# A two-layer recurrent block on one core: the first layer's weights split in eight parts between the turns of the last chunks, the router's gates made in two halves of 16 tiles

## What was changed

ScalarE rounds the weights in eight parts, two behind each of the last four copies to `xT`, in place of all at once behind the eighth; GpSimd takes each part's remainder when it is rounded. The logits of tiles 0 to 15 go to one PSUM bank and those of tiles 16 to 31 to another, each half has its own signal, and every step of the gates, and their turning, is made once for each half. `GATE_BANK` orders the banks in which the gates are turned. `PIECES_X` goes from 5 to 6.

```diff
@@ -86,7 +86,7 @@
 POOL_SELECTS = "X"
 POOL_SPREADS = ""
 
-PIECES_X = 5
+PIECES_X = 6
 
 
 
@@ -373,6 +373,7 @@
 
 
         split = sem("split")
+        w1_rounded = sem("w1_rounded")
         up_done = sem("up_done")
         act_done = sem("act_done")
         gated = sem("gated")
@@ -460,6 +461,13 @@
                    (cols[:, :, :], A["cols1"]), (rw1[:, :], A["rw1"]), (b1[:, :], A["b1"]), (b2[:, :], A["b2"])]
         x_dram = A["x"].rearrange("(t p) d -> p t d", p=P)
 
+        W1_PARTS = 8
+
+        GATE_BANK = [0, 1, 3, 4, 5, 6, 7, 2]
+
+        def w1_part(n):
+            return slice(n * TILES0 * P // W1_PARTS, (n + 1) * TILES0 * P // W1_PARTS)
+
         with nc.Block(no_gpsimd_drain=True) as blk:
             @blk.sync
             def _(sp):
@@ -486,20 +494,25 @@
                     act.wait_ge(mi_full, q + 1)
                     nc.scalar.activation(xT[:, q * CH:(q + 1) * CH], ps[:, q % 2, :], ACT.Copy
                                          ).then_inc(xt_ready, 1)
-                act.wait_ge(stage_in[0], 16)
-                nc.scalar.activation(w1hi[:, :], raw[:, :], ACT.Copy).then_inc(split, 1)
+                    if q >= NCH - W1_PARTS // 2:
+                        act.wait_ge(stage_in[0], 16)
+                        for m in range(2):
+                            w = w1_part(2 * (q - NCH + W1_PARTS // 2) + m)
+                            nc.scalar.activation(w1hi[:, w], raw[:, w], ACT.Copy).then_inc(w1_rounded, 1)
                 act.wait_ge(first_in, 16 * len(first_weights))
                 act.wait_ge(w_in, 16 * len(weights))
                 nc.scalar.activation(ident16[:, :], ident[:, :], ACT.Copy)
                 nc.scalar.activation(causal16[:, :], cst[:, :], ACT.Copy)
                 for m in range(2):
                     nc.scalar.activation(cols_lo[:, m, :], cols[:, m, :], ACT.Copy, scale=parts[:, m:m + 1])
-                act.wait_ge(lg_dif, 1)
-                nc.scalar.activation(ex[:, :, :], dif[:, :, :], ACT.Exp).then_inc(lg_exp, 1)
-                act.wait_ge(split, 2)
+                for half in range(2):
+                    h = slice(half * NT // 2, (half + 1) * NT // 2)
+                    act.wait_ge(lg_dif, half + 1)
+                    nc.scalar.activation(ex[:, h, :], dif[:, h, :], ACT.Exp).then_inc(lg_exp, 1)
+                act.wait_ge(split, W1_PARTS)
                 for n in range(8):
                     act.wait_ge(turned, n + 1)
-                    last = nc.scalar.activation(gT[:, n * 512:(n + 1) * 512], ps[0:16, n, :], ACT.Copy)
+                    last = nc.scalar.activation(gT[:, n * 512:(n + 1) * 512], ps[0:16, GATE_BANK[n], :], ACT.Copy)
                 last.then_inc(kept, 1)
 
             @blk.gpsimd
@@ -522,9 +535,11 @@
                 nc.gpsimd.memset(top8[:, :, :, :, :], 0.0)
                 nc.gpsimd.memset(lg[:, :, NE0:NE0 + 5], MASKED).then_inc(consts, 1)
 
-                pool.wait_ge(split, 1)
-                nc.gpsimd.tensor_tensor(w1lo[:, :], raw[:, :], w1hi[:, :].bitcast(F32), ALU.subtract
-                                        ).then_inc(split, 1)
+                for n in range(W1_PARTS):
+                    pool.wait_ge(w1_rounded, n + 1)
+                    w = w1_part(n)
+                    nc.gpsimd.tensor_tensor(w1lo[:, w], raw[:, w], w1hi[:, w].bitcast(F32), ALU.subtract
+                                            ).then_inc(split, 1)
 
             @blk.vector
             def _(dve):
@@ -544,37 +559,40 @@
                         dve.wait_ge(mi_full, q - 1)
                     nc.vector.tensor_scalar(xn[:, q % 2, t % CT, :], xall[:, t, :], mv[:, t, 0:1],
                                             rstd[:, t:t + 1], ALU.subtract, ALU.mult).then_inc(xn_ready, 1)
-                dve.wait_ge(scored1, 1)
                 dve.wait_ge(consts, 2)
                 dve.wait_ge(first_in, 16 * len(first_weights))
-                nc.vector.tensor_tensor(lg[:, :, 0:NE0],
-                                        ps[:, 3, :].rearrange("p (t e) -> p t e", e=16)[:, :, 0:NE0],
-                                        gb0[:, :].unsqueeze(1).broadcast_to([P, NT, NE0]), ALU.add
-                                        ).then_inc(lg_ready, 1)
-                dve.wait_ge(lg_ready, 1)
-                for t in range(NT):
-                    nc.vector.max(l8[:, t, :], lg[:, t, :]).then_inc(lg_max, 1)
-                dve.wait_ge(lg_max, NT)
-                nc.vector.tensor_tensor(dif[:, :, :], lg[:, :, 0:NE0],
-                                        l8[:, :, 0:1].broadcast_to([P, NT, NE0]), ALU.subtract
-                                        ).then_inc(lg_dif, 1)
-                nc.vector.tensor_copy(rep[:, :, 0:3], l8[:, :, 0:3]).then_inc(lg_ready, 1)
-                dve.wait_ge(lg_ready, 2)
-                for t in range(NT):
-                    nc.vector.match_replace(lt[:, t, :], rep[:, t, :], lg[:, t, :], TAKEN).then_inc(lg_taken, 1)
-                dve.wait_ge(lg_exp, 1)
-                nc.vector.reduce_sum(ws[:, :], ex[:, :, :], AX_X).then_inc(route, 1)
-                dve.wait_ge(route, 1)
-                nc.vector.reciprocal(rw[:, :], ws[:, :]).then_inc(route, 1)
-                dve.wait_ge(route, 2)
-                dve.wait_ge(lg_taken, NT)
-                nc.vector.scalar_tensor_tensor(out=dif[:, :, :], in0=lt[:, :, 0:NE0], scalar=IS_TAKEN,
-                                               in1=ex[:, :, :], op0=ALU.is_lt, op1=ALU.mult
-                                               ).then_inc(route, 1)
-                dve.wait_ge(route, 3)
-                nc.vector.tensor_tensor(gates[:, :, 0:NE0], dif[:, :, :],
-                                        rw[:, :].unsqueeze(2).broadcast_to([P, NT, NE0]), ALU.mult
-                                        ).then_inc(route, 1)
+                for half in range(2):
+                    n0, n1 = half * NT // 2, (half + 1) * NT // 2
+                    h = slice(n0, n1)
+                    dve.wait_ge(scored1, half + 1)
+                    nc.vector.tensor_tensor(lg[:, h, 0:NE0],
+                                            ps[:, 3 - half, 0:NT // 2 * 16].rearrange("p (t e) -> p t e", e=16)[:, :, 0:NE0],
+                                            gb0[:, :].unsqueeze(1).broadcast_to([P, NT // 2, NE0]), ALU.add
+                                            ).then_inc(lg_ready, 1)
+                    dve.wait_ge(lg_ready, 2 * half + 1)
+                    for t in range(n0, n1):
+                        nc.vector.max(l8[:, t, :], lg[:, t, :]).then_inc(lg_max, 1)
+                    dve.wait_ge(lg_max, n1)
+                    nc.vector.tensor_tensor(dif[:, h, :], lg[:, h, 0:NE0],
+                                            l8[:, h, 0:1].broadcast_to([P, NT // 2, NE0]), ALU.subtract
+                                            ).then_inc(lg_dif, 1)
+                    nc.vector.tensor_copy(rep[:, h, 0:3], l8[:, h, 0:3]).then_inc(lg_ready, 1)
+                    dve.wait_ge(lg_ready, 2 * half + 2)
+                    for t in range(n0, n1):
+                        nc.vector.match_replace(lt[:, t, :], rep[:, t, :], lg[:, t, :], TAKEN).then_inc(lg_taken, 1)
+                    dve.wait_ge(lg_exp, half + 1)
+                    nc.vector.reduce_sum(ws[:, h], ex[:, h, :], AX_X).then_inc(route, 1)
+                    dve.wait_ge(route, 4 * half + 1)
+                    nc.vector.reciprocal(rw[:, h], ws[:, h]).then_inc(route, 1)
+                    dve.wait_ge(route, 4 * half + 2)
+                    dve.wait_ge(lg_taken, n1)
+                    nc.vector.scalar_tensor_tensor(out=dif[:, h, :], in0=lt[:, h, 0:NE0], scalar=IS_TAKEN,
+                                                   in1=ex[:, h, :], op0=ALU.is_lt, op1=ALU.mult
+                                                   ).then_inc(route, 1)
+                    dve.wait_ge(route, 4 * half + 3)
+                    nc.vector.tensor_tensor(gates[:, h, 0:NE0], dif[:, h, :],
+                                            rw[:, h].unsqueeze(2).broadcast_to([P, NT // 2, NE0]), ALU.mult
+                                            ).then_inc(route, 1)
 
             @blk.tensor
             def _(pe):
@@ -593,13 +611,16 @@
 
                         pe.wait_ge(xt_ready, q - 1)
                         for t in range((q - 2) * CT, (q - 1) * CT):
-                            last = nc.tensor.matmul(ps[:, 3, t * 16:t * 16 + NE0], xT[:, t * P:(t + 1) * P],
+                            half, m = divmod(t, NT // 2)
+                            last = nc.tensor.matmul(ps[:, 3 - half, m * 16:m * 16 + NE0], xT[:, t * P:(t + 1) * P],
                                                     gw0[:, :], start=True, stop=True)
-                last.then_inc(scored1, 1)
-                pe.wait_ge(route, 4)
+                        if q - 1 in (NCH // 2, NCH):
+                            last.then_inc(scored1, 1)
                 pe.wait_ge(consts, 2)
                 for t in range(NT):
```

(4 more changed lines are left out.)

## The computation

```python
xn = _layernorm(x)
s = _L0_attn_ref(xn, Wq, Wk, Wv)                        # 16 heads of 8
# _L0_ffn_ref(xn):
shared_enc = _expert_stack(x, sW1, sb1, sW2, sb2).sum(0)   # 128 -> 512 -> 128
weights = softmax(x @ gW + gb)                              # 15 experts
topv, topi = top_k(weights, 3)
gated = (one_hot(topi, 15) * topv[..., None]).sum(-2)
router_enc = einsum(_expert_stack(x, rW1, rb1, rW2, rb2), gated)
x = x + s * silu(shared_enc + router_enc + xn)
# layer 1: causal attention that keeps the 32 best scores of a row,
# and 8 experts of 512, of which a token takes two
x = x + attn1(layernorm(x)) * silu(moe1(layernorm(x)))
```

## Baseline

| | |
|---|---|
| median of three runs | 1944.22 us |
| the profiled execution's own time | 1949.71 us |
| its span | 1947.6 us |
| busy, share of the span | TensorE 82%, VectorE 73%, ScalarE 70%, GpSimd 47% |
| granted TensorE clock, mean | 0.904 |
| the head, from the span's start to the main part's first work | 69.6 us |

### Profiler output for the unedited kernel

One profiled execution on the slowest core, in us unless ns is written; L12 is line 12 of the kernel. 1 busy time (PEld: TensorE's weight loads), 2 busy tenths in 40 slices (PEclk: granted clock), 3 DMA queues, 4 the chain that ended last, 5 costly groups with the idle time before them and its releaser, 6 DMA issues.

```text
span 1947.6 us, 35797 instructions
## 1 busy us (share of the span) xinstructions
PE 1598.7 (82%) x11102; PEld 1052.2 (54%) x11102; DVE 1426.6 (73%) x6603; ACT 1353.7 (70%) x2652; POOL 912.0 (47%) x851
## 2 busy tenths in 40 slices
PE   4699998988998898898899899767989888897333
PEld 4455555655655655655565555554656566665222
DVE  5214879977987888887897887887867676769464
ACT  2356877876876887886787787536887778786433
POOL 2351742652562482381372365123554555555673
PEclk9999999999999999999999899857999999997555
DMA  4231121121130130220121112001222222210111
GB/s 160 56 129 34 54 94 29 51 102 24 41 118 18 40 114 12 50 100 32 40 66 76 29 51 102 5 12 55 77 71 66 76 66 77 72 61 29 37 47 30
DMA packets 42911, 116.89 MB, mean 60 GB/s; under 512 B 7426, under 2 KB 16403, under 8 KB 41939
## 3 DMA queue, kind: packets, MB, share of 16 engines
q1 hardware_dynamic: 27312, 74.87, 11.6%
q0 software_dynamic: 12928, 38.55, 6.2%
q10 hardware_dynamic: 2482, 1.19, 0.2%
HBM read 102.00 MB, written 46.66 MB: 76 GB/s over the span
## 4 chain that ended last, share of the span: by engine, by line
PE 38%; DVE 17%; ACT 15%; issue 13%; POOL 12%; DMA 0%; ACTq 0%; DVEq 0%; POOLq 0%
PE ps L821 6%; PE ps L809 6%; DVE xr L1352 5%; DVE top L1345 4%; DVE mx L1321 4%; ACT e L1138 4%; POOL w L1704 3%; POOL hb L1617 3%; PE ps L932 3%; PE ps L894 3%; PE ps L833 2%; PE ps L883 2%; PE ps L800 2%; POOL slots_x L1692 2%; PE ps L939 2%
## 5 line engine op out<-in xcount | busy, mean ns | idle before, releaser
L1617 POOL TENSOR_TENSOR hb<-hb,gate 128x512 f32<-128x512 f32 x240 | 309.5, 1299 | 235.3 <-ACT hb L1096 234.3
L1352 DVE MATCH_REPLACE8 xr<-top,xr 128x96 f32<-128x96 f32 (+6 forms) x1344 | 402.5, 307 | 0.0
L1345 DVE MAX8 top<-xr 128x8 f32<-128x96 f32 (+6 forms) x1344 | 355.8, 311 | 8.4 <-DVE att L1395 7.4
L809 PE MATMUL ps<-hb,w 128*128 128x512 f32 x544 | 280.6, 605 | 0.0
L1321 DVE TENSOR_REDUCE mx<-ps 128x2 f32<-128x512 f32 x256 | 164.1, 687 | 151.1 <-PE ps L883 147.2
L1741 POOL TENSOR_TENSOR q<-full,high 128x256 fp32r<-128x256 f32 x64 | 47.2, 737 | 417.8 <-ACT high L1193 414.1
L1359 DVE SCALAR_TENSOR_TENSOR e<-xr,e 128x448 f32<-128x448 f32 (+1 forms) x164 | 145.5, 887 | 123.7 <-ACT e L1138 120.8
L1096 ACT ACTIVATE hb<-ps,b 128x512 f32<-128x512 f32 x272 | 182.0, 683 | 55.8 <-PE ps L802 53.9
L903 PE MATMUL ps<-ident,e 128*128 128x128 f32 x768 | 134.6, 304 | 73.0 <-ACT pts L1159 54.0
L800 PE MATMUL ps<-xhi,w1hi 128*128 128x512 f32 x272 | 176.1, 648 | 16.7 <-ACT hb L1096 9.1
L1138 ACT ACTIVATE e<-ps,nm 128x32 f32<-128x32 f32 (+7 forms) x512 | 149.9, 386 | 7.8 <-DVE xr L1352 6.3
(11 more groups left out here) (245 smaller groups left out, 3722.4 us busy)
## 6 DMA issues: line engine op xcount, KB each, us to landing
gate<-gates_t SPq DMA_DIRECT2D x120, 256.0 KB, 3.2
raw<-in_w_dram SPq DMA_DIRECT2D x1, 2176.0 KB, 14.2
w<-in_w_dram SPq DMA_DIRECT2D x1, 2176.0 KB, 17.0
xall<-in_x_dram SPq DMA_DIRECT2D x4, 512.0 KB, 6.9
out_dram<-xall SPq DMA_DIRECT2D x8, 256.0 KB, 2.3
slots_x<-g,idx POOLq DMA_INDIRECT x64, 2.6
w<-slots_y,slots POOLq DMA_INDIRECT x64
wq<-in_wq_dram ACTq DMA_DIRECT2D x2, 256.0 KB
```

Of the source, the lines that this page charges most:

```text
L809: nc.tensor.matmul(ACC, w2[:, t, :], hb[:, t % HB, :], start=(t == 0), stop=False).then_inc(down_done, 1)
L1345: nc.vector.max(top, src).then_inc(top_found, 1)
L1352: nc.vector.match_replace(rest, top, src, TAKEN).then_inc(top_taken, 1)
L1617: nc.gpsimd.tensor_tensor(h, h, gate[:, e % 4, :], ALU.mult).then_inc(gated, 1)
```

## Expected

The head's serial chain (logits, gates, turning, copies, store) was taken to delay everything behind it; the store at 52.4 in place of 64.35 us gains 12 us, the sixth piece counts zero, giving 1932.5 us, range 1923 to 1940.

## Measured

About level: a run takes 0.18% less time than it did.

The changed kernel takes 1941.23 us (median of 20 runs, 1935.74 to 1946.79) against 1944.22 us before (1939.66 to 1948.9). The ratio is 0.9982 with a 95% interval of 0.9974 to 0.9991, which is 3.5 us (1.7 to 5.1). The forecast was 1932.5 us, 12 us less than before, with a range from 1923 to 1940; the measured time lies above it.

A forecast was written before the change was run, and what follows sets the result against it.

The forecast's parts named there:

- The head moves the rest one for one: Start of the main part: it waits for all engines after the gates' store, so each microsecond off moves the rest forward.
- The subtraction was held by GpSimd's pass: Gates in the head: `dif` took 5.93 us, held by GpSimd's pass over the weights; passes in parts remove 5.3 us.
- the lower case: Head: gain of 9.5 us in place of 12 if the first half's `dif` is held until GpSimd is done.
- The store of the gates: End of the head: the store was to leave at about 52.4 us in place of 64.35.
- The second half's gates: Gates on VectorE in the head: second half starts at about 42.5 us, its gates are there at about 48.8.
- The turning of one half: End of the head: turning the second half's gates was to take 2.6 us in place of 5.22.
- The sixth piece counts as zero, the later steps give it back: Ahead of the row maxima: about 1.2 us pushed back in each of seven chunks, regained later; zero, 5 us either side.
- The strongest way to the other side: Sixth piece not won back: 2.5 us in each of seven chunks, about 1950 us; slower by over 0.3% had chance 0.04.

## Looking back

### Why the forecast of 12 us missed, with 3.5 measured

**The main cause.** The change does two things, and they work against each other. The new head alone makes the kernel 11.5 us faster (ratio 0.9941, 0.9925 to 0.9957); raising `PIECES_X` from 5 to 6, alone on the old head, makes it 7.4 us slower (1.0038, 1.0023 to 1.0052). Together they leave 3.5 us. What the sixth piece costs is lost where it pushes VectorE's row maxima (`mx`) of layer 0 back: TensorE, which makes the scores that they are taken of, then waited up to 2.09 us for one of them.

**The head moves the rest one for one: right.** The prediction said that a microsecond off the head's end moves everything behind it. With five more stores in the old head, the main part began 18.4 us later and the kernel took 17.9 us more.

**The subtraction was held by GpSimd's pass: right.** The prediction took VectorE's subtraction `dif` of the gates, 5.93 us, for held up by GpSimd's single pass over the weights, 9.35 us, and cut the pass in parts. The `dif` ended at 50.88 us, 0.5 us behind the pass. With the weights in parts it took 1.00 and 0.41 us for the two halves. With the weights whole again and the halves kept, another operation of two SBUF operands took 6.54 us, until GpSimd ended, where it takes 0.41 alone, and the kernel took 5.8 us more; part of that is ScalarE's, which also did the whole rounding ahead of the first half's exponential. The SBUF page of the Trainium skill (SBUF — State Buffer, section "SBUF: two separate sides") says that VectorE, with two SBUF inputs or in a two-port mode, and GpSimd share a pair of ports that one instruction holds to its end. The traces agree: with the weights whole again the held operation ended 0.27 us after the pass.

**The size of the head's gain, 12 us with 9.5 as the lower case: right in size.** The new head alone gave 11.5 us. The store of the gates was forecast at 52.4 us; in four traces with the new head it left at 51.59, 53.25, 54.01 and 54.08, before at 64.35. Some terms were a little off. The second half's gates were forecast from 42.5 us, with 1.35 us of maxima, 2.4 of replacements and 2.2 of small steps; that makes 48.5 us and not the 48.8 written, and they were there at 47.54. The turning of one half took 3.3 us and not 2.6. And GpSimd's parts hold VectorE too: four normalisations that took 1.11 us before took 4.86 beside them, which made TensorE's last turn wait. In the best of the four traces TensorE also ran faster for a while from 24 us on: a chunk's turn and logits came every 1.3 us, and every 2.45 us in the kernel before. The granted clock was recorded there as 1.00 from 24.1 to 27.5 us and 0.50 behind it, and the turns were back at 2.4 us with it. (The kernel before reads 1.00 in the same windows at its 2.45 us, so that the granted clock alone doesn't tell the rate there.) That trace's last turn began 3.6 us sooner than that of the new head with five pieces, its store 2.49 us sooner, and so did its main part (58.08 against 60.57).

**The sixth piece counts as zero, the later steps give it back: wrong, and this is the step that failed.** `PIECES_X` is how many pieces of the search for the 32 best scores of layer 1 VectorE does ahead of the row maxima. The prediction had seen the danger, with VectorE reaching the row maxima only 0.24 us before their input, and had said that about 1.2 us of search would push them back. It then let the later steps repay it, and it took the one row that it had read for all seven chunks. Both were wrong:

- The margin differs by chunk. With five pieces, VectorE is idle ahead of the maxima for 4.1 us in chunks 2 and 5, for 2.1 in 4 and 7, for 0.2 to 0.6 in chunk 1, and for 0.24 in 3 and 6. In the four chunks with 2 us or more the piece is free: in chunk 4 the wait went from 2.13 to 1.03 us and the maxima start 0.83 us behind their scores, as before. The 0.24 us were no spare time at all: in chunk 3 the maxima started 1.01 us behind the scores already in the kernel before, and the same 0.24 us stands ahead of them after the change, when they start 3.15 us behind.
- Where there is no margin, nothing is repaid. In chunks 3 and 6 two short operations for an attention output (`rc` and `att`) also come ahead of the maxima, and with six pieces the maxima started 2.4 to 3.2 us behind the first scores where it was 1.0 to 1.8. TensorE waited up to 2.09 us for them, as the chain goes from maxima to scores to exponentials and back. VectorE has idle time in the steps behind (1.39 us ahead of the maxima at 580.54 us), so that a piece taken out of them shortens nothing there. Chunk 3 took 2.65 us more in the mean and chunk 6 1.85 us, more than the 1.2 us of the piece.

With the piece in chunks 3 and 6 alone the new head took 4.9 us more than with five pieces, with it in the five others 1.9 us, the latter within the noise. The strongest way to the other side had this mechanism, with 2.5 us in each of seven chunks; the size is right for two of them.

**What stays open.** From first scores to last maximum the seven chunks show 5.2 us of the piece's 7.4 to 8.0 us. The interval of the times (4.5 to 10.1) holds 5.2, so that nothing more has to exist. And it isn't shown why chunks 3 and 6 lose more than 1.2 us. Part goes with TensorE's clock: in chunk 3 the mean granted clock, in rows of four traces, was

```profile
577.07:621.07 44.00, 37.84 (x255) 24.35 (x257) 32.20 (x92) 26.66 (x58) 6.36 (x6) 0.88 0.00 1
```

```profile
599.88:643.88 44.00, 37.19 (x262) 23.87 (x261) 32.95 (x96) 27.73 (x60) 6.34 (x6) 0.92 0.00 1
```

```profile
568.09:615.09 47.00, 38.97 (x255) 24.85 (x257) 33.06 (x97) 26.82 (x59) 6.35 (x6) 0.85 0.00 1
```

```profile
581.62:627.62 46.00, 37.70 (x255) 23.79 (x257) 32.23 (x92) 27.10 (x59) 6.36 (x6) 0.89 0.00 1
```

Columns are the window, its length, the busy time of TensorE, its weight load, VectorE, ScalarE and GpSimd, the granted clock, and DMA. The first two have five pieces (the kernel before, the longer head), the last two six (the changed kernel, the old head with six). The clock is lower with six in the mean, 0.87 against 0.90, but the first and the last row stand the other way round. With the piece in chunks 3 and 6 alone it was 0.96 there, and chunk 3 took 43.20 us where the same head with five pieces and a clock of 1.00 gave 41.99: 1.2 us, the piece and no more. Chunk 6 took 43.40 us with six pieces at a clock of 0.96 and 43.27 with five at the same clock, but 45.46 and 47.48 with six at 0.89 and 0.82, against 43.70 with five at 0.88. So the piece's own price in these chunks isn't settled beyond about 0.1 to 2 us, and whether TensorE's waits bring the lower clock on isn't shown.

### What to carry to other kernels

When a diff holds a second, small edit, price it at each place where it acts: read the idle time ahead of the first dependent instruction in every chunk, since one row says nothing of the others (0.24 us here, 4.1 us there). Work moved ahead on an engine is free up to that idle time, and past it costs in full unless the same engine is what limits the steps that it was taken from. A serial head that all engines wait for is worth its microseconds one for one, while one constant can undo most of its gain (7.4 to 8.0 of 11.5 us here).

### What the runs showed of the hardware

- VectorE and GpSimd exclude each other on more than operations of two operands. Beside GpSimd's eight parts (1.3 us each), four `TENSOR_SCALAR` with one SBUF tensor took 4.86 us in place of 1.11, each ending within 0.1 us behind one of the parts, and a `COPY` of 128x48 took 1.31 in place of 0.18. `MAX8` and `MATCH_REPLACE8` went on at 0.16 us beside them.
- Splitting GpSimd's pass in eight cost it 1.2 us (10.57 against 9.35), and ScalarE's rounding 1.4 us (eight times 0.647 against 3.82).
- The same head stored its gates 1.7 to 2.5 us sooner in one execution than in the three others (51.59 us against 53.25 to 54.08), and the difference seen in it is how fast TensorE's turns ran. The page "TensorE: Matmul & The Clock Gate" of the Trainium skill (section "What's actually happening") says that the activity window of the clock isn't tied to the kernel's start, and so the moment of a change varies from run to run. The traces agree as far as they go: turn and logits of a chunk came every 1.3 us between 24.8 and 27.4 us in one trace, and every 2.45 us in the three others with the same head.
